# First patch group and convolution weights in contraction slices, attention weights later in the queue

**Profile.** One profiled execution on the slowest core, in us unless ns is written; L12 is line 12 of the kernel. 1 busy time (PEld: TensorE's weight loads), 2 busy tenths in 40 slices (PEclk: granted clock), 3 DMA queues, 4 the chain that ended last, 5 costly groups with the idle time before them and its releaser, 6 DMA issues. The chain is left out here.

```text
span 936.5 us, 13335 instructions
## 1 busy us (share of the span) xinstructions
PE 835.0 (89%) x5580; PEld 626.2 (67%) x5580; DVE 485.2 (52%) x795; ACT 267.6 (29%) x580; POOL 150.8 (16%) x164
## 2 busy tenths in 40 slices
PE   6999999999999699279898999897768999999988
PEld 3667667577566467257666877765655888767766
DVE  2151633623868989974543888965162111456220
ACT  1233333334443133125442121132332111214331
POOL 0414224030210505000000322200000222100000
PEclk9999999999999989678899999998778999999999
DMA  9512312200201000035103000000002002000000
GB/s 306 176 42 75 117 38 80 80 37 16 103 1 52 26 1 0 1 132 234 49 15 115 1 1 1 0 1 2 2 1 96 1 1 90 0 1 1 13 12 24
DMA packets 13236, 45.52 MB, mean 49 GB/s; under 512 B 2616, under 2 KB 5668, under 8 KB 12280
## 3 DMA queue, kind: packets, MB, share of 16 engines
q1 hardware_dynamic: 12408, 44.63, 13.5%
q0 software_dynamic: 768, 0.04, 0.4%
HBM read 43.48 MB, written 1.15 MB: 48 GB/s over the span
## 5 line engine op out<-in xcount | busy, mean ns | idle before, releaser
L685 PE MATMUL ps<-yT,arena 128*128 128x272 f32 x576 | 145.8, 397 | 11.2 <-DVE arena L1916 9.1
L440 PE MATMUL ps<-arena 128*128 128x257 f32 x576 | 131.4, 386 | 12.8 <-ACT arena L978 11.3
L413 PE MATMUL ps<-arena 128*128 128x384 f32 x384 | 133.8, 492 | 9.0 <-DMA arena<-x_rest_dram 9.0
L685 PEld LDWEIGHTS ps<-yT,arena 128*128 128x128 f32 x576 | 109.8, 192 | 36.1 <-issue 9.1
L440 PEld LDWEIGHTS ps<-arena 128*128 128x128 f32 x576 | 109.3, 192 | 36.6 <-issue 10.0
L1359 POOL TENSOR_TENSOR arena<-arena 128x272 f32<-128x272 f32 x64 | 51.3, 802 | 386.7 <-ACT arena L1174 376.5
L413 PEld LDWEIGHTS ps<-arena 128*128 128x128 f32 x384 | 73.3, 192 | 58.6 <-issue 11.4
L1916 DVE TENSOR_TENSOR arena<-arena,ps 128x272 f32<-128x272 f32 x72 | 31.3, 436 | 123.7 <-POOL arena L1359 76.4
L711 PE MATMUL ps<-arena 128*128 128x272 f32 x288 | 79.5, 400 | 1.6 <-DVE arena L1916 1.5
L1174 ACT ACTIVATE arena<-ps 128x272 f32<-128x272 f32 x72 | 28.3, 397 | 162.7 <-PE ps L685 162.7
L978 ACT ACTIVATE arena<-ps 128x514 f32<-128x514 f32 x72 | 42.9, 599 | 83.0 <-PE ps L440 76.9
(11 more groups left out here) (284 smaller groups left out, 1187.7 us busy)
## 6 DMA issues: line engine op xcount, KB each, us to landing
arena<-x_main_dram SPq DMA_DIRECT2D x24, 768.0 KB
arena<-experts_dram SPq DMA_DIRECT2D x9, 768.0 KB, 11.1
arena<-weights_scratch SPq DMA_DIRECT2D x4, 1088.0 KB, 7.6
arena<-x_rest_dram SPq DMA_DIRECT2D x24, 114.0 KB
arena<-w_dram SPq DMA_DIRECT2D x2, 1024.0 KB, 6.6
out_dram<-hT SPq DMA_DIRECT2D x4, 272.0 KB, 2.5
wattn<-attn_qkvg_dram SPq DMA_DIRECT2D x1, 1024.0 KB, 10.3
wtok<-l_qkv_dram SPq DMA_DIRECT2D x1, 768.0 KB
```

Of the source, the lines that this page charges most:

```text
L413: mm(ps[:, g % 2, 0:CONV_N], w_conv[:, kk, m * P:(m + 1) * P], x_main[r][:, kk, :], start=(kk == 0), stop=False)
L440: last = mm(ps[:, b + s, 0:KVN], patch_emb[:, kk, j * P:(j + 1) * P], w_kvc[:, kk, s, 0:KVN], start=(kk == 0), stop=(kk == 1))
L685: last = mm(ps[:, 2 + 2 * (n % 2) + w, 0:CH], w_exp[:, e, w, k, h * P:(h + 1) * P], yT[:, k, cols(s, c)], start=(k == 0), stop=(k == 1))
```

**Old kernel.**

| what | value |
|---|---|
| time, median of 3 runs | 939.17 us (937.75 to 942.08) |
| the profiled execution: time, span | 938.29 us, 936.5 us |
| TensorE matmul busy (PE) | 835.0 us, 89% |
| VectorE (DVE), ScalarE (ACT), GpSimd (POOL) busy | 52%, 29%, 16% |
| granted TensorE clock over the span | 0.949 |
| 0 to 9.00 us: PE busy, DMA | 0.00 us, 223 GB/s |
| 9.00 to 13.00 us: PE busy, DMA | 3.95 us, 404 GB/s |
| 40.00 to 100.00 us: PE busy | 60.00 us |

**Reference program.**

```python
# x: (64, 3, 168, 168), patches of 14x14 -> 12x12 patches, C = 256, windows of 3x3
pe  = conv(pixel_values, conv_w, stride=14)            # contraction of 3*14*14 = 588
red = pe averaged over each 3x3 window; win = the 9 patches of each window
q   = ln(red, la_ln_q) @ la_wq
kv  = ln(win, la_ln_kv) @ la_wkv
agg = softmax(q*scale @ k) @ v                         # in each window
local_out = red + agg @ la_proj_w + la_proj_b
gq  = ln(class_emb, ga_ln_q) @ ga_wq                   # class query: no image data
gkv = ln(local_out, ga_ln_kv) @ ga_wkv
...                                                    # class token, then 4 more blocks:
                                                       # attention, experts, retention, ffn
```

**Modification.** The convolution weights and group 0 are loaded slice by slice, each pair with a semaphore of its own; TensorE works on both output halves of group 0 slice by slice, in two banks. Group 1 is loaded ahead of the vectors and the attention weights. The small jobs start one step later or more, and `class_query` follows after the last step.

```diff
-            load(w_conv, a["w_conv"], "w_conv_in")
-            load(w_convr[0:K_REST, :], a["w_convr"], "w_conv_in")
-            load_x(0)
+            for k in range(4):
+                load(w_conv[:, k, :], a["w_conv"][:, k, :], f"first_in{k}")
+                load(x_main[0][:, k, :], a["x_main"][0][:, k, :], f"first_in{k}")
+            load(w_convr[0:K_REST, :], a["w_convr"], "x_in0")
+            load(x_rest[0][0:K_REST, :], a["x_rest"][0], "x_in0")
+            load_x(1)
             load(vec[:, :], a["vec"], "w_first_in")
             load(ident[:, :], a["ident"], "w_first_in")
             load(w_kv, a["la_wkv"], "w_first_in")
             load(w_lq, a["la_wq"], "w_first_in")
-            for g in range(1, XRING):
+            for g in range(2, XRING):
                 load_x(g)
...
+            def conv_first():
+
+                for kk in range(4):
+                    pe.wait_ge(sem(f"first_in{kk}"), 32)
+                    for m in range(2):
+                        mm(ps[:, m, 0:CONV_N], w_conv[:, kk, m * P:(m + 1) * P], x_main[0][:, kk, :],
+                           start=(kk == 0), stop=False)
+                pe.wait_ge(sem("x_in0"), 32)
+                for m in range(2):
+                    mm(ps[:, m, 0:CONV_N], w_convr[0:K_REST, m * P:(m + 1) * P], x_rest[0][0:K_REST, :],
+                       start=False, stop=True).then_inc(sem("conv_ready"), 1)
+
+            def conv(i, beside=None, first=0):
...
-                for g in range(2 * NCG):
+                for g in range(first, 2 * NCG):
...
-            pe.wait_ge(sem("w_conv_in"), 32)
-
             pe.wait_ge(sem("bank_filled"), 1)
-            conv(0, {0: weight_means, 1: kv_bias, 2: q_bias, 3: class_stats, 5: class_query})
+            conv_first()
+            conv(0, {2: weight_means, 3: kv_bias, 4: q_bias, 5: class_stats}, first=2)
+            class_query()
```

More of the change, by code:

```diff
@@ L399, in q_bias @@
                 last.then_inc(sem("q_brow"), 1)
-            def conv(i, beside=None):
-                for g in range(2 * NCG):
+            def conv_first():
[10 more added lines that the diff above has]
+                for g in range(first, 2 * NCG):
                     c, m = g // 2, g % 2
```

**Estimate beforehand.** Only the first load was taken to bound the kernel, at its start, with TensorE then busy without a gap. Terms -4 + 3.2 + 0.8 = 0, a little off for a possibly shorter chain: 938.7 us, range 935.0 to 942.3.

**Outcome.** New time over old: 1.0091, so slower.

| | before | after |
|---|---|---|
| median of 4 runs | 938.51 us | 947.52 us |
| ratio, 95% interval | | 1.0091 (1.0058 to 1.0125) |
| the profiled execution: time, span | 938.29, 936.5 us | 946.7, 944.9 us |
| mean granted TensorE clock | 0.949 | 0.944 |
| TensorE, VectorE busy | 835.0, 485.2 us | 836.7, 489.6 us |

A forecast was written before the change was run, and what follows sets the result against it.

The forecast's parts named there:

- the price of that chain: Between class statistics and first key-value product: chain loses its cover, 4.5 us in all, 1.3 there before, so 3.2 us added.
- the late attention weights: Loaded behind group 1's 0.9 MB, some 2.5 us later; first TensorE user also later, near 16 us, so counted at nothing.
- The one way to end slower: At the start: late slices win only 1.5 us, weight means wait, idle slows TensorE in full; about 943 us.
- TensorE is busy without a gap, so what is won or lost early stays: From 9.05 us into later iterations: a microsecond won or lost before the first key-value product should stay in the total.
- Loading in slices wins some 4 us: First load and group 0: first slice in at some 4.5 us, group 0 ends near 13 instead of 17.5; 4 us won.
- After the idle time TensorE is slow, I count 0.8 us: Matmuls after the bare class chain: 32 took 9.29 instead of 7.60 us after idling 3.27; half the 1.7 counted, 0.8.

**Why the prediction was wrong.**

I forecast no change, 938.7 us in 935.0 to 942.3; it came out at 947.5, outside the range and slower. The main cause of the measured outcome is the class token's chain between the last convolution step and the first key-value product: with that part of the change alone, the old loads kept, the kernel took 948.96 us, 1.0101 times the kernel before (1.0065 to 1.0137); with the chain covered by window products in the changed kernel, it took 941.01 us, 1.0009 times. Two steps of the forecast failed: the price of that chain, 3.2 us against 7.5 measured, and the late attention weights, counted at nothing against 4.1 us. The one way to end slower that I had described (late slices, and weight means that wait for the attention weights) did not come about: the first slice was in at 3.92 us, and the weight means had to wait only where ScalarE's evictions were no longer held, 0.2 us.

Point by point:

- **"TensorE is busy without a gap, so what is won or lost early stays": right up to 295 us, and nearly so behind it.** The changed kernel ended iteration 0 (the first of eight rounds over the windows) 10.3 us late and kept exactly that up to 295 us; its span was longer by 8.4 us at the end.
- **"Loading in slices wins some 4 us": right as far as the first patch group goes, too high behind it.** TensorE began at 3.92 us (forecast 4.5) and had group 0 done by 12.35 (forecast 13, against the 17.5 reckoned for before). With the class chain covered and the evictions freed of their wait, 2.8 us of it were left at the end of iteration 0. In that kernel the first 16 matmul rows took 8.42 us instead of 7.13, and TensorE then waited 0.89 us for group 1.
- **"The attention weights come 2.5 us later, but their first user on TensorE comes later too, so I count nothing": this step failed.** VectorE could begin to scale them 5.1 us later (16.23 instead of 11.12), with the loads at 236 instead of 279 GB/s in the first 13 us. And I looked for the users of the weights, not for the waiters on their semaphore. ScalarE waits for it ahead of its first eviction (the copy of a finished convolution bank to SBUF), which does not read the weights. Group 0 was done at 12.35 us, its eviction began at 16.15, TensorE idled 4.83 us, and the next 8 matmuls took 4.75 instead of 2.74 us. With that wait moved behind the evictions the idle time was 1.24 us. At the end of iteration 0 that was a gain of 2.95 us with the class chain bare, and of 4.1 us with it covered.
- **"The bare class chain adds 3.2 us": right that it lies bare, but the term left out a wait for GpSimd, and this is the larger error.** The chain is the small instructions on VectorE and ScalarE that lead from the class token's statistics to its query; TensorE had convolution work beside it before, and none after the change. Measured: 7.5 us at the first product in the kernel before with only the class jobs moved (44.42 instead of 36.88). I had added up rows from a place where GpSimd was idle. Moved behind the last convolution step, the chain runs at the moment when the last eviction lets GpSimd begin its sums of 2.61 and 2.34 us. One VectorE instruction grew from 0.22 to 2.56 us and the next pair from 0.39 to 2.43: 4.4 us, and 3.2 + 4.4 makes the 7.5 measured, to a tenth. With GpSimd's sums put off until after the query, the two were 0.22 and 0.39 us again and the chain from statistics to product fell from 8.83 to 4.22 us. The Trainium skill, SBUF — State Buffer, section Who interferes with whom, says that a VectorE instruction with two SBUF inputs contends with a GpSimd instruction that reads SBUF, and that one in a two-port mode, which `tensor_scalar` can enter, contends with GpSimd; whoever issues first has the shared port pair for the whole instruction, and the other is blocked. The trace agrees: the one-element instruction has two SBUF inputs and ended 0.02 us after GpSimd's addition; the pair behind it is `tensor_scalar`, and ended 0.19 us after the next one. No row shows in which mode that pair ran.
- **"After the idle time TensorE is slow, I count 0.8 us": right in kind, low in size.** The first 32 products took 8.31 instead of 7.17 us, 1.1 us, and 1.4 with the class jobs moved alone (8.56); they were not slow where the chain was covered (7.18). The granted clock shows it in the changed kernel (stretch, length, busy time of PE, PEld, DVE, ACT, POOL, then granted clock, DMA share, GB/s):

```profile
17.10:21.70 4.60, 4.53 (x8) 2.55 (x9) 0.96 (x6) 0.69 (x2) 0.00 (x0) 0.57 1.04 333
37.60:45.00 7.40, 0.17 (x4) 0.09 (x3) 6.38 (x10) 1.17 (x4) 5.08 (x3) 0.77 0.35 123
46.00:50.00 4.00, 3.92 (x13) 3.30 (x14) 0.16 (x1) 0.60 (x1) 3.61 (x7) 0.70 0.00 0
50.00:54.00 4.00, 4.00 (x20) 3.48 (x19) 0.00 (x0) 1.20 (x2) 0.21 (x1) 1.00 0.02 4
```

  The clock is 0.57 behind the first hole and 0.70 behind the second, means of time at 1.2 and at 2.4 GHz, and 1.00 once TensorE has worked again.

The sum by measured terms, at the end of iteration 0: the slices -2.8 us, the eviction stall with the slow matmuls behind it +4.1 us, the bare chain +9.0 us (of which 4.4 by GpSimd, 3.2 the chain itself, the rest mostly the slower matmuls), together the 10.3 us measured.

Do local gains show in the total? The end of iteration 0 in the traced execution, and the time by the ratio (1% as 9.4 us), both against the kernel before:

| kernel | end of iteration 0 | time, with its interval |
|---|---|---|
| the change | +10.3 us | +8.6 us (5.5 to 11.7) |
| the change, evictions not held | +7.4 us | +7.9 us (5.2 to 10.6) |
| the change, GpSimd's sums put off | +8.4 us | +6.7 us (3.8 to 9.5) |
| the change, class chain covered | +1.3 us | +0.8 us (-1.9 to 3.6) |
| the change, chain covered and evictions not held | -2.8 us | -2.6 us (-5.7 to 0.5) |
| before, with the class jobs moved | +8.9 us | +9.5 us (6.1 to 12.9) |

Each local difference lies inside the interval of its time, so the runs do not show that any of it is lost on the way. They do not settle single steps of 2 to 4 us either. The mean granted clock differs from one execution of the same kernel to the next (0.945 to 0.953 in 27 executions of the kernel before, whose times were 935.0 to 945.7 us), and in the one traced execution with the eviction wait moved, the gain went in a stretch where the granted clock was 0.90 instead of 1.00.

What stays open: whether an earlier or later stretch shifts where the clock falls, why the loads in slices moved fewer GB/s, and whether the change with both losses mended beats the kernel before (0.9972, 0.9939 to 1.0005).

**What to carry to other kernels.**

When a load is put later, list all waiters on its semaphore on every engine, not the readers of its data; an engine that waits ahead of its first job holds all its other work. When small work moves out from under a cover, its price is the length of its chain with what runs beside it at the new place, not the sum of its old rows: ask what else the same event sets off, here GpSimd's sums. A change for an early start needs the whole stretch up to the next steady stage checked: here two new holes of 4.8 and 7.2 us outweighed a start that was 5.1 us earlier.

**What the runs showed of the hardware.**

- A VectorE instruction on one element per partition took 2.56 or 2.57 us instead of 0.22 beside a GpSimd addition, in every kernel in which the two met (the change and four of the five variants), and the wait stands in the profile as its busy time. GpSimd, which had begun first each time, was not slowed: 2.61 or 2.62 and 2.34 to 2.36 us with VectorE beside it, 2.61 and 2.35 without.
- TensorE's slow start is paid in the early pieces too, and varies: the same 16 matmul rows of group 0 took 6.86, 6.94, 7.13, 8.04 and 8.42 us in five kernels with the same first loads in the same order, where 16 at the later pace take 5.5 (twice 2.74); a part of that may be short waits for slices. The granted clock stands at 1.00 there (3.9 to 11 us of the changed kernel), and also where the kernel before took 4.64 us for its first 8 and 2.74 for later ones; so at the start the durations tell the pace, and the column does not.
- Loads in slices moved less at the start: 231 to 244 GB/s in the first 13 us in five kernels, 279 and 296 in the two that load in whole pieces.
- The two class jobs on TensorE are tiny (0.50 and 0.45 us), but an idle TensorE around them costs twice: 7.2 us of waiting, and then the next 32 products take 1.1 to 2.4 us longer. After a wait of only 2.85 us they still took 1.7 us longer (8.86 instead of 7.17).
